# Attention scores of images 1 to 3 from x and one folded projection, with a DMA copy to the other partitions

**Profiler page.** How to read it: one execution, slowest core, us unless ns; L and a number is a source line. 1 busy time by engine, 2 the same in 40 slices (tenths; PEclk the granted TensorE clock), 3 DMA queues, 4 the chain that set the end, 5 groups by cost and what they waited for, 6 DMA issues and landing times.

```text
span 162.7 us, 2614 instructions
## 1 busy us (share of the span) xinstructions
PE 144.3 (89%) x948; PEld 67.7 (42%) x951; DVE 113.3 (70%) x266; ACT 88.6 (54%) x143; POOL 55.4 (34%) x106
## 2 busy tenths in 40 slices
PE   7888999999999999999999997999799998899400
PEld 2252422224232322222355853785367643388300
DVE  2386598897699897999833453688861667684891
ACT  3346364757557777658626007995390717422571
POOL 7018999999999700000000000000082000000360
PEclk9999999999999999999999999999999999999955
DMA  3495000000000000000000000000000000000007
GB/s 96 123 288 246 4 0 2 0 2 0 0 6 0 0 0 0 0 4 0 0 0 0 0 2 4 0 0 0 0 0 4 0 0 0 0 4 6 0 7 251
DMA packets 1884, 4.27 MB, mean 26 GB/s; under 512 B 208, under 2 KB 592, under 8 KB 1744
## 3 DMA queue, kind: packets, MB, share of 16 engines
q1 hardware_dynamic: 1728, 3.98, 7.5%
q10 hardware_dynamic: 144, 0.13, 0.3%
HBM read 3.06 MB, written 1.05 MB: 25 GB/s over the span
## 4 chain that ended last, share of the span: by engine, by line
PE 61%; DVE 21%; issue 9%; ACT 5%; DMA 2%; DVEq 0%; ACTq 0%
PE ps L402 13%; PE ps L372 12%; PE ps L361 11%; PE ps L415 11%; DVE nmax L897 5%; DVE dz L805 3%; PE ps L549 2%; DMA wbc<-wa 2%; DVE box_t L1087 2%; PE ps L335 2%; PE ps L324 2%; PE ps L558 2%; PE ps L418 1%; DVE rz L799 1%; DVE img L812 1%
## 5 line engine op out<-in xcount | busy, mean ns | idle before, releaser
L595 ACT ACTIVATE probs<-ps,nmax 128x1024 f32<-128x1024 f32 x32 | 35.7, 1115 | 27.4 <-DVE nmax L897 26.8
L897 DVE TENSOR_REDUCE nmax<-ps 128x1 f32<-128x1024 f32 x32 | 39.0, 1219 | 6.8 <-PE ps L361 6.5
L372 PE MATMUL ps<-probs,dz 128*64 128x512 f32 x128 | 33.4, 615 | 0.8 <-DVE dz L805 0.4
L361 PE MATMUL ps<-c,b 64*128 64x512 f32 x128 | 32.0, 613 | 0.5 <-ACT probs L595 0.5
L402 PE MATMUL ps<-img,wq 128*128 128x512 f32 x84 | 23.7, 422 | 2.7 <-ACT img L595 1.7
L1186 POOL TENSOR_SCALAR x<-y,ev_bias 128x512 f32<-128x512 f32 x4 | 4.5, 1135 | 56.3 <-ACT y L595 56.0
L402 PEld LDWEIGHTS ps<-img,wq 128*128 128x128 f32 x84 | 15.0, 189 | 12.5 <-issue 5.4
L415 PE MATMUL ps<-img,wq 64*128 64x512 f32 x72 | 19.4, 414 | 0.2
L418 PE MATMUL ps<-img,wq 64*128 64x512 f32 x72 | 19.5, 415 | 0.0
L361 PEld LDWEIGHTS ps<-c,b 64*128 64x128 f32 x128 | 11.0, 186 | 18.3 <-issue 9.3
L372 PEld LDWEIGHTS ps<-probs,dz 128*64 128x64 f32 x128 | 6.5, 135 | 24.8 <-DVE dz L805 12.6
(11 more groups left out here) (150 smaller groups left out, 193.2 us busy)
## 6 DMA issues: line engine op xcount, KB each, us to landing
wraw<-wconv SPq DMA_DIRECT2D x1, 1152.0 KB, 8.6
xd<-x SPq DMA_DIRECT2D x4, 256.0 KB, 5.4
out<-box_t SPq DMA_DIRECT2D x4, 256.0 KB, 2.7
consts<-cst SPq DMA_DIRECT2D x1, 327.0 KB, 5.2
wdd<-wa SPq DMA_DIRECT2D x1, 192.0 KB, 2.4
parm<-par SPq DMA_DIRECT2D x1, 163.0 KB, 2.8
wbc<-wa ACTq DMA_DIRECT2D x1, 131.0 KB, 3.9
```

Source lines behind the costliest of these rows:

```text
L361: last = mm(o[:, 512 * p:512 * p + 512], b32[across, b % 2, j], c32[across, b % 2, :], start=True, stop=True)
L372: last = mm(y[64 * p:64 * p + 64, :], dz[:, g % 4, :], probs[:, g % 3, 512 * p:512 * p + 512], start=False, stop=t == JT - 1)
L595: return nc.scalar.activation(o, i, f, **kw)
L897: V.tensor_reduce(nmax[:, i:i + 1], slot(("S", i)), AX.X, ALU.min).then_inc(max_ready, 1)
```

**Old kernel.**

| what | value |
|---|---|
| median of 3 runs | 165.16 us (164.45 to 165.81) |
| time of the profiled execution | 164.68 us |
| its span in the profile | 162.7 us |
| outside the span | about 2.0 us |
| PE, DVE, ACT, POOL busy | 89%, 70%, 54%, 34% of the span |

**Computes.**

```python
N = H * W                                         # 1024 points
b_ = conv1x1(x, w1, b1).reshape(B, C, N)
c_ = conv1x1(x, w2, b2).reshape(B, C, N)
d_ = conv1x1(x, w3, b3).reshape(B, C, N)
scores = jnp.einsum('bci,bcj->bij', c_, b_)
A = jax.nn.softmax(scores, axis=1)                # over i
attn = jnp.einsum('bcj,bkj->bck', d_, A)
e = x + alpha * attn.reshape(B, C, H, W)
out = conv1x1(e, wd1, bd1) + conv1x1(e, wd2, bd2)
```

**Patch.** For images 1 to 3 B and C are gone. With G = W2^T (W1 x + b1) the scores are, up to terms of j alone, x_i . G_j. So PE needs x itself as the moving operand and G as the stationary one.

- The weights of G and its bias are made once: SP loads `wg` (W1 and W2 untransposed, 64 KB) ahead of `consts`; behind S2 PE makes W1^T W2 and W2^T b1 (two small matmuls into bank 7); behind S3's `normalise` DVE copies them out (`score_weights`, two instructions, the tiles `wgg` and `ng`).
- G of an image is a 64 by 64 matmul for each half across the diagonal, as C was, and ACT writes it to `g32` (128x512) with the bias and the sign turned. Its residual partner is now that of the image before: G1 goes with R0, G2 with R1, G3 with R2. R3 goes alone, behind S21 and ahead of V18.
- G1 stands behind S4, G2 behind S6, G3 behind S13 (`G_AFTER`). D stays.
- G of a half lies on the partitions of the other half. The scores of a half of i need both halves of G on the partitions of that half. SP copies `g32` with its halves swapped into `g_other` by two DMAs of 128 KB for each image, issued when ACT has written `g32`. S8, S16 and S24 wait for them (`g_in`).
- R0 comes behind V0 and V1, so V0 begins the bank in place of R0. The bank for bias and weights of G is that of image 1, which R1 begins later.
- Image 0 keeps B and C, and its tiles go as before. ACT's write of B for images 1 to 3 goes, and the list of uses falls from 44 to 41.

The core of the diff:

```diff
-def c_after(b):
-    return 5
-def b_after(b):
-    return 1 if b == 0 else 0
+G_AFTER = {(0, 4): 1, (0, 6): 2, (1, 5): 3}
+R_LAST = (2, 5)
...
-            if b + 1 < NB and t in (b_after(b), c_after(b), D_AFTER):
-                uses.append(({b_after(b): "B", c_after(b): "C", D_AFTER: "D"}[t], b + 1))
+            if b + 1 < NB and t == D_AFTER:
+                uses.append(("D", b + 1))
+            if (b, t) in G_AFTER:
+                uses.append(("G", G_AFTER[b, t]))
...
             sp.dma_start(xd[:, 1, :], x[:, HALF:2 * HALF]).then_inc(x_in[1], 16)
+            sp.dma_start(wg[0:64], wg_raw).then_inc(wg_in, 16)
             sp.dma_start(consts[:], cst).then_inc(cst_in, 16)
...
+            for b in range(1, NB):
+                sp.wait_ge(act_step, act_after[("G", b)])
+                for half in range(2):
+                    sp.dma_start(g_other[64 * half:64 * half + 64, b - 1, :],
+                                 g32[64 - 64 * half:128 - 64 * half, b - 1, :]).then_inc(g_in[b - 1], 16)
...
+            def residual(b, p):
+                if p == 0 and b >= 2:
+                    pe.wait_ge(gen[0], b - 1)
+                q = slice(64 * p, 64 * p + 64)
+                mm(ps[q, 6 + b % 2, :], wds[q, 64 * p:64 * p + 64], xd[q, b, :], start=b >= 1, stop=False)
...
+                if kind == "G":
+                    pe.wait_ge(g_ready, 2)
+                    for p in range(2):
+                        q, across = slice(64 * p, 64 * p + 64), slice(64 - 64 * p, 128 - 64 * p)
+                        residual(b - 1, p)
+                        last = mm(o[across, 0:HALF], wgg[q, :], xd[q, b, :], start=True, stop=True)
+                    last.then_inc(bc_ready, 1)
+                    return
...
-                    pe.wait_ge(act_step, act_after[("B", b)])
-                    pe.wait_ge(act_step, act_after[("C", b)])
+                    pe.wait_ge(act_step, act_after[("G", b)])
+                    pe.wait_ge(g_in[b - 1], 32)
...
+                    if b == 0:
+                        rows, cols = b32[across, j], c32[across, :]
+                    else:
+                        of_j = g_other if t // (JT // 2) == p else g32
+                        first = 128 * (t % (JT // 2))
+                        rows, cols = of_j[q, b - 1, first:first + 128], xd[q, b, :]
+                    last = mm(o[:, 512 * p:512 * p + 512], rows, cols, start=True, stop=True)
...
-                if g == 0:
-                    mm(y, wds[:], xd[:, b, :], start=True, stop=False)
...
+                    if i == 2:
+                        pe.wait_ge(wg_in, 16)
+                        pe.wait_ge(w_val, 2)
+                        mm(ps[:, 7, 128:192], wg[0:64, 0:128], wg[0:64, 128:192], start=True, stop=True)
+                        mm(ps[:, 7, 192:193], wg[0:64, 128:256], wbc[0:64, 256 + P_B1:257 + P_B1],
+                           start=True, stop=True).then_inc(g_fold, 1)
+                    if divmod(i, JT) == R_LAST:
+                        residual(NB - 1, 0)
+                        residual(NB - 1, 1)
```

More of the change, by code:

```diff
@@ L88, in attention_uses, with build @@
                 uses.append(("D", 0))
-            if b + 1 < NB and t in (b_after(b), c_after(b), D_AFTER):
-                uses.append(({b_after(b): "B", c_after(b): "C", D_AFTER: "D"}[t], b + 1))
+            if b + 1 < NB and t == D_AFTER:
+                uses.append(("D", b + 1))
+            if (b, t) in G_AFTER:
+                uses.append(("G", G_AFTER[b, t]))
     return uses
-def build(nc, x, wa, wconv, par, cst, out):
+def build(nc, x, wa, wg_raw, wconv, par, cst, out):
     uses = attention_uses()
@@ L168, in build @@
         xd = sa("xd", [NB, HALF])
-        b32 = sa("b32", [2, HW])
-        c32 = sa("c32", [2, HALF])
+        b32 = sa("b32", [HW])
+        c32 = sa("c32", [HALF])
+        g32 = sa("g32", [NB - 1, HALF])
+        g_other = sa("g_other", [NB - 1, HALF])
+        wg = sa("wgr", [256])
+        wgg = sa("wgg", [C])
+        ng = sa("ng", [1])
         d32 = sa("d32", [2, JT, C])
@@ L359, in scores @@
                 for p in range(2):
-                    across = slice(64 - 64 * p, 128 - 64 * p)
-                    last = mm(o[:, 512 * p:512 * p + 512], b32[across, b % 2, j], c32[across, b % 2, :],
-                              start=True, stop=True)
+                    q, across = slice(64 * p, 64 * p + 64), slice(64 - 64 * p, 128 - 64 * p)
+                    if b == 0:
[5 more added lines that the diff above has]
+                    last = mm(o[:, 512 * p:512 * p + 512], rows, cols, start=True, stop=True)
                 last.then_inc(s_ready, 1)
@@ L372, in values @@
                     last = mm(y[64 * p:64 * p + 64, :], dz[:, g % 4, :], probs[:, g % 3, 512 * p:512 * p + 512],
-                              start=False, stop=t == JT - 1)
+                              start=g == 0, stop=t == JT - 1)
                 last.then_inc(pv_done, 1)
@@ L595, in run, with g_out @@
                 return nc.scalar.activation(o, i, f, **kw)
[L597 to L603, removed]
+            def g_out(b):
+                act.wait_ge(g_ready, 2)
+                act.wait_ge(bc_ready, 2 + b)
+                run(g32[:, b - 1, :], slot(("G", b))[:, 0:HALF], ACT.Identity, bias=ng[:], scale=-1.0)\
                     .then_inc(act_step, 1)
@@ L626, in _ @@
             act.wait_ge(bc_ready, 1)
-            run(c32[:, 0, :], slot(("C", 0))[:, 0:HALF], ACT.Identity, bias=nb2[:], scale=-1.0).then_inc(act_step, 1)
+            run(c32[:], slot(("C", 0))[:, 0:HALF], ACT.Identity, bias=nb2[:], scale=-1.0).then_inc(act_step, 1)
             act.wait_ge(bc_ready, 2)
-            run(b32[:, 0, HALF:HW], slot(("B", 0))[:, HALF:HW], ACT.Identity, bias=head(P_B1))\
+            run(b32[:, HALF:HW], slot(("B", 0))[:, HALF:HW], ACT.Identity, bias=head(P_B1))\
                 .then_inc(act_step, 1)
@@ L775, in first_half_of_b @@
                 for cols in (slice(0, 128), slice(128, HALF)):
-                    V.tensor_scalar(b32[:, 0, cols], slot(("B", 0))[:, cols], head(P_B1), None, ALU.add)\
+                    V.tensor_scalar(b32[:, cols], slot(("B", 0))[:, cols], head(P_B1), None, ALU.add)\
                         .then_inc(b_first, 1)
@@ L782, in value_weights, with score_weights @@
                 V.tensor_scalar(wval[:], ps[:, 7, 0:64], alpha, None, ALU.mult).then_inc(w_val, 1)
-                link(V.tensor_scalar(brow[:], ps[:, 7, 64:128], alpha, None, ALU.mult))
+                V.tensor_scalar(brow[:], ps[:, 7, 64:128], alpha, None, ALU.mult).then_inc(w_val, 1)
+            def score_weights():
+                dve.wait_ge(g_fold, 1)
+                V.tensor_copy(wgg[:], ps[:, 7, 128:192]).then_inc(g_ready, 1)
+                V.tensor_scalar(ng[:], ps[:, 7, 192:193], -1.0, None, ALU.mult).then_inc(g_ready, 1)
             def d_out(b):
                 dve.wait_ge(d_ready, b + 1)
+                if b == 0:
+                    dve.wait_ge(w_val, 2)
                 if b >= 2:
@@ L906, in _ @@
                         low_part(0, b - 1)
+                if i == 3:
+                    score_weights()
                 if i == 5:
@@ L1246 @@
         twice(twice(l0["w3"]), 1), diagonal(l0["wd1"].T), diagonal(l0["wd2"].T)], axis=1)
+    wg = np.concatenate([twice(l0["w1"], 1), twice(l0["w2"], 1)], axis=1)
     def taps(w, picks):
```

14 lines of the change are left out of this document (4 added, 10 removed).

**After the run.** The kernel now needs 0.85% less time.

The changed kernel takes 163.36 us (median of 11 runs, 163.00 to 164.63); the kernel before, run beside it, takes 164.72 us (11 runs). The ratio is 0.9915, with an interval of 0.9887 to 0.9942: about 1.4 us off, 0.9 per cent, which lies on the faster side and within the 1% that the prediction calls no change. The forecast was 163.3, from a lead of 1.6 us.

What follows compares the result with a forecast made beforehand. PE's busy time was taken to hold waits, with DVE the pace from S8 to V9 and S16 to V15. Start-up lead 1.34 us, taken as 1.6 with a cheaper `dz`, nothing elsewhere: 163.3 us, range 161.5 to 165.4.

Steps and rivals of the forecast that it cites:

- a lead of 1.6 us: How much earlier PE's work comes after V9 and down to the end; forecast range 1.2 to 2.2 us, chance 0.58.
- two bases: The profiled execution, 164.68 us, giving 163.1, and the median, 165.16 us, giving 163.6; the forecast 163.3 lies between.
- The start-up: From D of image 0 to S8: D1 1.97 us ahead, S8 at 26.44 instead of 27.78, a lead of 1.34 us.
- B2 and B3 worth nothing: From S8 to V9 and S16 to V15 DVE is the pace, so removing these matmuls from PE gains nothing.
- rival A: PE is the pace all through and each removed matmul counts: 3.1 us off, 161.9 us; chance 0.16.
- A cheaper `dz` worth 0.3 us: From S8 to V9 a `dz` of 0.64 us could fall to 0.25 away from POOL; lead taken as 1.6, not 1.3.
- Rival B: One or two more `dz` lie beside POOL, up to 0.57 us each: lead 0.5 us, 164.4 us; chance 0.14.
- Rival C: G1's copy lands late, at 30.1, and S8 waits: 2.1 us slower, 167.0 us; chance 0.12 together with Rival D.
- Rival D: Score tiles from `xd` and G do not run their halves side by side; at most a share of Rival C's chance.
- R3: End of image 2, alone in place of C3 with R3: 1.01 us, no wait for ACT's write, cover 0.34 us.

Runs made afterwards that it cites:

- the first experiment: The changed kernel with two matmuls of B's size put back on PE ahead of S9 and of S17: 163.19 us, ratio 0.9865 to the kernel before.

**Why the prediction was right.**

**The time: nearer than the sum.** The forecast of 163.3 missed the time by 0.06 us, and that is luck. It took 1.6 us off the mean of two bases, 164.92; the kernel before took 164.72 beside the changed one, and 1.4 us came off. The two errors of 0.2 us cancel.

**The start-up: right in its mechanism, the lead mis-sized by 0.20 us.** S2 at the old place of B1, the small matmuls in the gap, R0 gone and `wgg` and `wg` in time: all as forecast, and D of image 1 has 2.05 us of lead where 1.97 was forecast. R0 put back costs its 1.05 us, B1 put back 0.56; the rest of the 2.05 is put down to the slot, not shown. At S8 the lead was 1.14 instead of 1.34. The term is the 0.96 us of a score tile, which I took as half of a pair and also used where G stands between the two tiles. The rows tell three prices: 0.86 us for a group between two score tiles of the same tiling (B in the earlier trace rows, and the matmul put back in the first experiment), 0.96 for a tile with a group of another tiling on one side (S8 and S9 as a pair), 1.06 with one on both (S5 above; S6 and S7 too, 1.06 each). With G2 moved away S6 and S7 took 1.92 together instead of 2.12, while B2 put back between S8 and S9, of their tiling, added no more than its own 0.86: it is the change of tiling that costs. From S3 to S8 the five tiles S3 to S7 took 1.06, 1.01, 1.06, 1.06 and 1.06, 5.25 us for the forecast's 4.80; the values took a little less than priced, and S3 started 0.14 sooner, which leaves 0.20. S4, behind D, which has a score tile's tiling, and S3, behind a gap, fit less well: each has another tiling on one side only and took more than 0.96. Splitting a pair with another tiling is not free. The Trainium skill has this in "TensorEngine Tiling (Array Packing)", section "Key Properties": a change of the tiling mode drains TensorE. The trace agrees in that such a border costs time, about 0.1 us by the two pairs; the draining itself no row shows.

**B2 and B3 worth nothing: right.** The first experiment puts them back at no cost in the time, and at V15 PE's wait grew by just B3's 0.86 us. With that rival A falls.

**A cheaper `dz` worth 0.3 us: wrong.** I took 1.6 rather than 1.3 us in the hope that the `dz` of 0.64 in the chain to V9 would fall clear of POOL. It took 0.62, and the one ahead of V9 took 0.45 where it had taken 0.25: that is the chain's 6.66 us for 6.48, and the lead of 0.95 at V9. A little came back later, where `dz` of S11 and of S13 took 0.26 for 0.43 and 0.42. Over the first 21 `dz` it is 9.36 us against 9.22: even. So the lead at the end, 1.37, is the 1.14 that image 0 left at S8 and some luck, and the 1.3 us without the hope would have been the better term.

**Rival B.** Its mechanism is real, as the kernel with POOL late shows, at up to 0.57 us for a `dz`. But POOL took back next to nothing here on the sum, 0.14 us. The dear `dz` of S18 (0.83, before 0.26) fell where it costs nothing: it was over at 56.07, and V18 came at 58.88. That cover is not R3's, which the forecast counted on; without R3 V18 would still have come at 57.88.

**Rival C.** The copy had some 2.8 us to spare (forecast 2.5). Made late, it costs as that rival was priced, lateness less lead: 2.43 less the 1.14 at S8 is 1.29 us behind the kernel before, and the ratio gives 1.3; at the taps the profile shows only 0.4. **Rival D** did not come: S8 takes 0.97 us.

**R3.** 1.00 us, no wait, cover 0.35 us: as forecast to 0.01.

**What to carry to other kernels.**

Ask at each place which engine is late there, and count an edit only where its engine is: the same G2 costs 0.8 us ahead of S8, where PE is the pace, and little behind it, where DVE is. Work that has to be added belongs where its engine waits, and work can be left where it is covered; moving G2 and G3 in that way gave 1.5 us more at the taps, and 1.8 with DVE's gains moved too, where the whole change had given 1.4. Price a matmul group by its neighbours, since alternating tilings cost about 0.1 us a border here, and look behind the stretch when an interfering engine is held off: its own work then comes due.

**What was not expected of the hardware.**

**The first matmuls can take nearly twice as long, and the column for the granted clock does not show it.** PE's timeline of the start in the kernel before:

```profile
4.68 1.08 PE L325 MATMUL ps<-xd,wbc 64*64 64x512 f32 x4 [0.53 <-DMA wbc<-wa]
5.69 1.13 PE L341 MATMUL ps<-xd,wbc 64*128 64x512 f32 x4
```

and in the kernel with B1 put back:

```profile
5.19 1.97 PE L335 MATMUL ps<-xd,wbc 64*64 64x512 f32 x4 [0.85 <-DMA wbc<-wa]
7.09 2.08 PE L359 MATMUL ps<-xd,wbc 64*128 64x512 f32 x4
```

whose busy time from 4 to 10 us reads (columns as in the earlier trace rows):

```profile
4.00:10.00 6.00, 5.15 (x12) 1.08 (x11) 1.14 (x5) 1.37 (x2) 0.00 (x0) 1.00 0.56 134
```

The same instructions take 1.97 and 2.08 us instead of 1.08 and 1.13, nearly twice as long, which is the ratio of TensorE's two levels, 1.2 and 2.4 GHz; yet the column reads 1.00. Ahead of them PE had stood 0.85 us for the weights' DMA, in the other execution 0.53. In the ten profiles of this study the first projection started at 4.38 to 4.91 us in six, and there the second took 1.13 us (the first 1.08 to 1.92); it started at 4.97 to 5.20 in the other four, and both were slow. With it D of image 0 starts at up to 13.33 us instead of 10.35, half a microsecond of which is the later start of the projection. Whether the clock is the cause was not tried; nor does one profile of the kernel before tell whether the change has a part in it. In all nine profiles with the change D starts later than in that one, but a gain of 1.40 us in all, with 1.37 behind the start-up, leaves little room. It goes with the scatter of one kernel's times by 2 to 4 us (162.82 to 166.70 with B1 put back, 163.65 to 167.77 for the kernel before beside it): the four executions in which the second projection took 2.08 us lie 0.6 to 3.1 us above the median of their kernel, the other six at most 0.5. So a single total settled little here, and the starts from D did.

**What a `dz` costs depends on the execution, too.** POOL's tables begin at 13.2 to 14.6 us in all profiles but the one that holds them, while D moves by up to 3 us. So the attention meets POOL at another point each time, and single `dz` go from 0.25 to 0.83 us: the `dz` of S14 took 0.82 before, 0.83 after, 0.25 with B2 and B3 put back. Differences of under about a microsecond between two profiles, behind S8, should not be read as the effect of an edit: the first experiment was 0.90 us ahead for no reason that its edit gives.
